# A two-layer language tower on one core: attention of the second layer with transposed projections and tiled score products

## The chip, the cores and the metric

One core of a Trainium2 chip runs the whole program. The time is device microseconds from launch to end. The kernel before was timed three times: 1739.6 us is the median, 1737.7 and 1741.88 us the ends.

## What is computed

16 sequences of 128 tokens pass through two layers of width 512: embedding, a state-space layer, a dense gated product with looked-up weights (stages A to C of the kernel), then attention and the router (stage D), then a mixture of experts with shared experts (stage E). The change lies in stage D alone. Its part of the reference, cut:

```python
x  = layernorm(h)                                   # h: (16, 128, 512)
qc = rmsnorm(x @ Wcq, g_q)                          # 192 wide
q_nope, q_rope = qc @ Wdq, qc @ Wdqr                # 16 heads x 32 ; 16 heads x 64
kvc = rmsnorm(x @ Wckv, g_kv)                       # 128 wide
k_nope, v = kvc @ Wdk, kvc @ Wdv                    # 16 heads x 32 each
k_rope = x @ Wkr                                    # 64 wide, the same for all heads
q = concat([q_nope, rope(q_rope)]); k = concat([k_nope, rope(k_rope)])      # 96 wide
attn = softmax(q @ k.T / sqrt(96))                  # 128 x 128, per head, no mask
h = h + (attn @ v) @ Wo
x3 = layernorm(h); logits = x3 @ router_w.T         # 64 experts, top 4; x3 goes to its expert slots
```

## The kernel before

Stage D works on pairs of sequences, eight pairs (`B // 2`), p = 0, 1 inside a pair. Everything is fp32. PSUM has eight banks: `A_AB` 0 to 3 are emptied by ACT (semaphores `act_full`, `act_free`), `V_AB` 4 to 7 by DVE (`dve_full`, `dve_free`). `attn(j, ...)` on each engine is one pair; pair 0 and pair 7 are written out, pairs 1 to 6 are a hardware loop (`e.Fori`).

For a pair TensorE (PE) does, in program order: the query projections (L1104 with 128 rows of latents, L1105 with the other 64, 512 columns each), keys and values (L1108, L1110), all with the tokens as the stationary side, so the results have tokens on partitions; the transposes of 16 heads of queries and of keys, 96 wide, for both sequences (`turn`, L766, copied by ACT into `qT`, `kT`); then the steps of `HEAD_STEPS`: "X" transposes the next pair's input, "S" makes the scores of four heads (L1144, one product over 96 rows per head), "C" the next pair's latents (L1078), "T" transposes the probabilities `pb`, "V" multiplies them with the values (L1159, 32 columns per head, the transposed probabilities stationary), "L" transposes the next pair's latents. Between them stand the router's steps of the pair before: `route_turn`, `route_logits` (L1193), `route_places` (L1201, L1202). At the end: transposes of the normalised output `ob` (into `oT`), and the output projection (L1175).

DVE turns the queries (L1890 to L1894: two products with cosine and sine from PSUM, and an addition into `qa`), copies keys into `ka` (L1897, L1867), finds the row maxima of the scores (L1909) and scales them (L1910), normalises (`ri`, L1927, L1929), adds to `hres` (L1939), and does the router's arithmetic (`route_x`, `route_choose`, `route_slots`). ACT copies PSUM banks (L1242) and takes exponentials with row sums (L1467, per head). POOL makes the inverse roots (L694, L696) and issues the scatters of routed rows (`scatter_pair`, L704: 16 indirect DMAs a pair). `link` on DVE waits for the end of the instruction before going on. Each stage ends with a barrier for all engines.

Of the kernel before, what the change touches and what calls it, by code (L numbers as in the profile page):

```python
# [18 lines left out]
I32 = mybir.dt.int32  # L19
# [36 lines left out]
C_N = C_META + 2 * E * CAP // P  # L56
ACC = B * P + CAP
# [41 lines left out]
def tower(nc, a, out, stop=None):  # L99
    with ExitStack() as ctx:  # L100
# [3 lines left out]
        def sbuf(scope, name, shape, dt=F32):  # L104
# [114 lines left out]
        islot = sbuf(s2, "islot", [P, 2, TOPK], I32)  # L219
        meta = sbuf(s2, "meta", [P, 2, TOPK, 2])  # L220
# [4 lines left out]
        wo = sbuf(s2, "wo", [P, KD, D])  # L225
        gqb = sbuf(s2, "gqb", [P, QL])
# [4 lines left out]
        qct = xa  # L231
        qa = sbuf(sd, "qa", [P, 2, H1, HQ])
        ka = sbuf(sd, "ka", [P, 2, H1, HQ])
        rt1 = sbuf(sd, "rt1", [P, 8, RD])
        rt2 = sbuf(sd, "rt2", [P, 8, RD])
        va = sbuf(sd, "va", [P, 2, D])

        qT, kT = (wreg[0:HQ, c:c + 2 * H1 * P].rearrange("p (s h t) -> p s h t", s=2, h=H1)
                  for c in (2 * KD * SHF, 2 * KD * SHF + 2 * H1 * P))
        mx = sbuf(sd, "mx", [P, 2, H1])  # L240
        nmx = sbuf(sd, "nmx", [P, 2, H1])
        rs = sbuf(sd, "rs", [P, 2, H1])
        ri = sbuf(sd, "ri", [P, 2, H1])
        pb = sbuf(sd, "pb", [P, 2, 2, D])
        pT = sbuf(sd, "pT", [P, 2, 2, D])

        qa_rows = qa[:].rearrange("p s h w -> p s (h w)")
        ob, oT, scratch = (qa_rows[:, :, c * D:(c + 1) * D] for c in range(3))
        oT = oT.rearrange("p s (a b) -> p s a b", a=KD)
# [5 lines left out]
        rwT = wreg[:, 2 * KD * SHF + 4 * H1 * P:2 * KD * SHF + 4 * H1 * P + KD * E].rearrange("p (k e) -> p k e", k=KD)  # L255
# [9 lines left out]
        hot = rt2[:].rearrange("p (s k) e -> p s k e", s=2)  # L265
# [46 lines left out]
        lat_in, lat_ready, rope_ready, mx_ready, o_ready = (  # L312
            sem(x) for x in ("lat_in", "lat_ready", "rope_ready", "mx_ready", "o_ready"))
# [52 lines left out]
        A_DN, V_DN, V_RN = 22, 6, 2  # L366
        A_S, V_S = A_D + B * A_DN, V_D + B * (V_DN + V_RN)

        def attention_rings(j):


            routed = 0 if isinstance(j, int) and j == 0 else j - 1
            early = 0 if isinstance(j, int) and j == B // 2 else 2
            return (Ring(A_AB, A_D + 3 * early + j * 2 * A_DN, early),
                    Ring(V_AB, V_D + early + j * 2 * V_DN + routed * 2 * V_RN, early))

        HEAD_STEPS = (("X", 0), ("S", 0), ("S", 1), ("C", 0), ("T", 0), ("S", 2), ("T", 1), ("V", 0), ("S", 3),
                      ("T", 2), ("V", 1), ("T", 3), ("V", 2), ("L", 0), ("V", 3))  # L380
# [34 lines left out]
        def score_places(last):  # L415

            k, places = 4 + 16, {}
            for what, g in HEAD_STEPS:
                if what == "S":
                    places[g] = k  # L420
                if what in "ST" or what == "X" and not last:
                    k += 2
                elif what == "L" and not last:
                    k += 4
            return places
# [7 lines left out]
        def _(e):  # L433
# [7 lines left out]
            for dst, src in ((emb[:], a["emb"]), (cst[:], a["consts"]), (nw[:], a["nw"].partition_broadcast(P))):  # L441
                e.dma_start(dst, src).then_inc(ld_0, 16)
# [34 lines left out]
            if stop != "B":  # L477
                barrier(e, 2)
                e.dma_start(wq3[:], a["wq3"]).then_inc(ld_q, 16)
                for dst, src in ((gqb[:], a["gq"].partition_broadcast(P)), (gkb[:], a["gkv"].partition_broadcast(P)),  # L480
# [64 lines left out]
        def _(e):  # L545
# [110 lines left out]
            def ffn(base, seen_x, nf, experts):  # L656
# [10 lines left out]
                if experts:  # L667
                    scatter_pair(B // 2 - 1, xr_last)
# [20 lines left out]
            if stop == "C":  # L689
                return  # L690
# [31 lines left out]
            def attn(j, ahead, route, scatter):  # L722
# [6 lines left out]
                if ahead:  # L729
                    powers_x(s, j + 1)  # L730
# [1403 lines left out]
```

## Time and profile before

| | |
|---|---|
| median of the timed runs | 1739.6 us |
| the profiled execution | 1726.4 us, its span 1724.6 us |
| PE busy | 1577.4 us, 91% of the span |
| DVE, ACT, POOL busy | 48%, 37%, 24% |
| mean granted TensorE clock | 0.919 |

The spans of pairs in stage D are read from the start of one pair's first query projection to the next one's. PE's busy time counts an instruction from start to its modelled end, so neighbours overlap; where a stretch of instructions is named by its first start and their number, the start of what follows gives the spacing.

### The profile page before, as it was taken

Reading aid. Unit: us, or ns where it says so; the run is one execution under the profiler, and the core shown is the slowest. Engines: PE = TensorE matmul, PEld = TensorE weight load, DVE = VectorE, ACT = ScalarE, POOL = GpSimd, SP = SyncE. Lnnn points to the kernel's source line nnn. Section 1 sums busy time; section 2 is a strip of 40 time slices with the busy share of each in tenths; the row PEclk is TensorE's granted clock in tenths of the full one; section 3 lists DMA queues with packets and bytes.
Section 4 is the critical chain, followed back from the end, with each engine's and each line's share of the span. In section 5 each row is a group of like instructions: output and inputs, shape, how many; then the busy total and the mean of one; then the engine's idle time right before and its main releaser. Section 6 shows DMA issues by size and latency. Waiting matters only on the chain.

```text
span 1724.6 us, 27002 instructions
## 1 busy us (share of the span) xinstructions
PE 1577.4 (91%) x8944; PEld 1111.6 (64%) x8944; DVE 826.6 (48%) x1671; ACT 637.5 (37%) x1496; POOL 418.1 (24%) x500
## 2 busy tenths in 40 slices
PE   5989999699999999799999999999965999999998
PEld 3545555487878878556856757658654866666677
DVE  5578897453313121335555555655544433232255
ACT  5666776233111111143643534535412322222121
POOL 3456775100000000001041431422435012112110
PEclk8688998699999999879998899998976999999999
DMA  4434444000000000310010100000001258888964
GB/s 168 165 100 134 144 145 61 6 1 1 0 1 1 1 1 1 109 79 1 2 50 1 48 31 10 24 11 7 10 6 63 76 151 250 265 245 257 271 195 138
DMA packets 68020, 139.07 MB, mean 81 GB/s; under 512 B 19136, under 2 KB 19648, under 8 KB 67136
## 3 DMA queue, kind: packets, MB, share of 16 engines
q1 hardware_dynamic: 53568, 112.51, 20.1%
q0 software_dynamic: 14336, 25.13, 6.1%
q8 instruction: 59, 0.97, 0.2%
q14 instruction: 57, 0.47, 0.1%
HBM read 99.09 MB, written 47.02 MB: 85 GB/s over the span
## 4 chain that ended last, share of the span: by engine, by line
PE 62%; issue 7%; POOL 4%; DVE 4%; ACT 2%; DMA 1%; POOLq 1%; DVEq 0%; SPq 0%; ACTq 0%
PE psum L927 37%; PE psum L766 6%; PE psum L1159 3%; PE psum L1175 3%; PE psum L971 3%; PE psum L1144 2%; PE psum L986 2%; POOL slots_x L704 2%; POOL slots_meta L704 1%; PE psum L1105 1%; PE psum L1104 1%; PE psum L1193 1%; PE psum L1078 1%; DMA rb<-in_rb 1%; DMA slots_meta<-meta,islot 1%
## 5 line engine op out<-in xcount | busy, mean ns | idle before, releaser
L1782 DVE TENSOR_TENSOR sg<-sg,psum 128x512 f32<-128x512 f32 (+1 forms) x76 | 52.3, 688 | 353.8 <-PE psum L927 353.6
L1378 ACT ACTIVATE sg<-psum 128x512 f32<-128x512 f32 (+1 forms) x76 | 45.5, 599 | 278.1 <-PE psum L927 278.1
L1261 ACT ACTIVATE qt<-mb,lutb,lutd 128x832 f32<-128x832 uint8 x140 | 142.3, 1070 | 5.0 <-DVE wreg L1574 3.6
L927 PE MATMUL psum<-xhi,whi 128*128 128x512 f32 (+1 forms) x352 | 140.3, 399 | 1.8 <-DVE xlo L1751 1.5
L927 PE MATMUL psum<-xhi,wlo 128*128 128x512 f32 (+1 forms) x352 | 139.6, 397 | 0.0
L927 PE MATMUL psum<-xlo,whi 128*128 128x512 f32 (+1 forms) x352 | 139.3, 396 | 0.0
L1242 ACT ACTIVATE hhi<-sg 128x512 fp32r<-128x512 f32 (+1 forms) x76 | 48.0, 632 | 197.1 <-DVE sg L1782 197.1
L1467 ACT ACTIVATE pb<-psum,nmx 128x128 f32<-128x128 f32 x256 | 90.1, 390 | 66.6 <-DVE nmx L1910 66.6
L927 PE MATMUL psum<-xhiS,shi 128*128 128x512 f32 x256 | 104.7, 409 | 1.6 <-DVE xlo L1751 1.5
L927 PE MATMUL psum<-xlo,shi 128*128 128x512 f32 x256 | 101.1, 395 | 0.0
L927 PE MATMUL psum<-xhiS,slo 128*128 128x512 f32 x256 | 100.9, 394 | 0.0
L661 POOL TENSOR_SCALAR veps<-mv 128x1 f32<-128x1 f32 x32 | 9.4, 293 | 366.8 <-DVE mv L1711 325.0
L694 POOL TENSOR_SCALAR veps<-mv 128x1 f32<-128x1 f32 x32 | 6.1, 191 | 375.5 <-DVE mv L1843 314.3
L853 PEld LDWEIGHTS psum<-xg,lg 64*64 64x64 f32 x2048 | 73.9, 151 | 32.8 <-issue 21.0
L835 PE MATMUL psum<-segr,cst 128*128 128x512 f32 x128 | 78.1, 697 | 17.2 <-ACT lg L1274 15.6
L1574 DVE COPY_PREDICATED qt<-psum,qt 128x832 f32<-128x832 uint8 x80 | 85.9, 1088 | 6.9 <-ACT qt L1261 2.6
L679 POOL DMA_INDIRECT acc<-yE,xix x32 | 50.2, 1569 | 142.5 <-DMA acc<-yE,xix 136.6
L853 PE MATMUL psum<-xg,lg 64*64 64x16 f32 x2048 | 83.0, 218 | 0.2
L873 PE MATMUL psum<-owT,yT 128*128 128x512 f32 x128 | 80.0, 782 | 1.6 <-ACT yT L1242 1.6
L927 PEld LDWEIGHTS psum<-xhi,whi 128*128 128x128 f32 (+1 forms) x352 | 65.8, 187 | 19.4 <-DVE xlo L1751 3.5
L927 PEld LDWEIGHTS psum<-xhi,wlo 128*128 128x128 f32 (+1 forms) x352 | 65.8, 187 | 16.8
L927 PEld LDWEIGHTS psum<-xlo,whi 128*128 128x128 f32 (+1 forms) x352 | 66.0, 187 | 16.4
(253 smaller groups left out, 3511.1 us busy)
## 6 DMA issues: line engine op xcount, KB each, us to landing
wE<-in_wexp SPq DMA_DIRECT2D x32, 1024.0 KB, 7.6
wE<-in_wexp SPq DMA_DIRECT2D x32, 512.0 KB, 5.2
acc<-zrow SPq DMA_DIRECT2D x33, 256.0 KB, 5.1
qi<-in_lutidx SPq DMA_DIRECT2D x20, 416.0 KB, 3.7
slots_x<-zrow SPq DMA_DIRECT2D x32, 256.0 KB, 4.5
xgE<-slots_x SPq DMA_DIRECT2D x32, 256.0 KB, 4.8
wE<-acc SPq DMA_DIRECT2D x32, 256.0 KB, 3.9
wreg<-in_shw SPq DMA_DIRECT2D x1, 4096.0 KB, 12.4
```

Of the source, the lines that this page charges most:

```text
L704: e.indirect_dma_start(dst, bass.IndirectOffsetOnAxis(ap=islot[:, p, k:k + 1], axis=0), src, None, bounds_check=E * CAP - 1, oob_is_err=Fa ...
L766: return e.transpose(dst, src, ident[0:w, 0:w])
L835: e.matmul(a_bank(("S", i, g)), cst[:, C_GT:C_GT + P], segr[:, g, :, :].rearrange("p a b -> p (a b)"), start=True, stop=True).then_inc(act ...
L853: t = e.matmul(psum[z, 4 + i % 2, c:c + HP], lg[z, g, h, :], xg[z, i % 2, c:c + HP], start=True, stop=True)
L873: t = e.matmul(ps, yT[:, k, :], owT[:, k, :], start=k == 0, stop=k == KD - 1)
L927: t = e.matmul(out, lhs[x], rhs[y], start=first and n == 0, stop=last and n == 2)
L971: t = e.matmul(ps[r], xgT[:, h, k, r], wE[:, h, x, 0:2 * D].rearrange("p (c k n) -> p k c n", c=2, k=KD)[:, k], start=k == 0, stop=k == KD ...
L1159: t = e.matmul(ob_ps[p][:, c:c + HD], pT[:, p, g % 2, h * P:(h + 1) * P], va[:, p, c:c + HD], start=True, stop=True)
L1261: e.activation(qt[:, t - 1, :] if t else wreg[:, chunk(n)], mb0[:, n % 2, :], ACT.Identity, scale=lutd[:, t:t + 1], bias=lutb[:, 2 * t:2 * ...
L1467: t = e.activation(pb[:, p, g % 2, h * P:(h + 1) * P], ps[:, h * P:(h + 1) * P], ACT.Exp, bias=nmx[:, p, hh:hh + 1], scale=SC, accum_out=r ...
L1574: e.copy_predicated(table(t), mask(b).bitcast(U8), table(u)).then_inc(sel_done, 1)
L1782: tt(sg[0:m, f % 2, :], sg[0:m, f % 2, :], ps[0:m, :], ALU.mult).then_inc(h_ready, 1)
```

## The change

Stages A, B, C and E stay as they are. In stage D:

- **Transposed projections.** Queries and plain keys are made with the weights as the stationary side and both sequences' latents (`qcT`, 256 columns) as the moving side, so they come out with head dimensions on partitions; the 64 transposes of `qa` and `ka` a pair are gone. The host orders the rotary weights by halves, so the two halves of a rotated head lie in two column blocks of the same partitions (`rope_queries`, `turn_queries`); its addition moves to POOL (`add_rope`). The factor 1/sqrt(96) goes into `gqb` once.
- **Row tiles.** The scores of four heads are made in four row tiles of 32 rows, each into its own bank (0 to 3), as three products per head (plain, first and second half of the rotary part) that accumulate. One `scores` makes all 16 heads of a sequence.
- **Column tiles.** `weigh` multiplies with 32 value columns stationary in four column tiles and 128 columns of `PT` moving; the output comes out transposed, so the transposes of `ob` are gone.
- **Row sums.** `rs` from ACT's exponentials, inverted by DVE, are repeated over 32 columns by POOL (`spread_sums`), transposed by PE (`turn_sums`), copied by ACT (`copy_sums`), and multiplied in by DVE (`normalize`).
- **Padded query weights.** The last 64 rows of `wdq` and `qcT` are zero, so the second product runs over 128 rows.
- **Orders.** All engines' orders are written out for the eight pairs with no hardware loop, staggered: pair j's softmax stands beside pair j+1's projections, pair j+2's input and pair j-1's router. The heads use two banks for ACT (4, 5) and two for DVE (6, 7). The copies of the router's transposes move from DVE to ACT; `meta` and `islot` get a second copy.

The core of the diff:

```diff
+            e.memset(qcT[QL - P:P, 1, :], 0.0).then_inc(pad_ready, 1)
+            e.memset(wdq[QL - P:P, 1, :], 0.0).then_inc(pad_ready, 1)
...
+            def spread_sums(j, p):
+                    e.wait_ge(ri_ready, 2 * j + p + 1)
+                    e.tensor_copy(rrep[:].rearrange("p (h w) -> p h w", w=HD),
+                                  ri[:, p, :].unsqueeze(2).to_broadcast([P, H1, HD])).then_inc(rrep_ready, 1)
+            def add_rope(n, g):
+                    e.wait_ge(turned_ready, 4 * n + g + 1)
+                    e.tensor_tensor(QR[:, g, :, :], rA[:, g % 2, :, :], rB[:, g % 2, :, :], ALU.add).then_inc(rope_ready, 1)
...
+            for j in range(-3, NP + 1):          # POOL
+                i, n = j - 1, j + 1
+                release(j - 3)
+                powers_route(s, i)
+                spread_sums(j, 0)
+                powers_latents(s, n)
+                scatter(j - 2, 0)
+                add_rope(n, 0)
+                add_rope(n, 1)
+                add_rope(n, 2)
+                spread_sums(j, 1)
+                add_rope(n, 3)
+                scatter(j - 2, 1)
+                powers_x(s, j + 3)
...
+            def queries(out, c):
+                e.matmul(out, wdq[:, 0, c:c + P], qcT[:, 0, :], start=True, stop=False)
+                return e.matmul(out, wdq[:, 1, c:c + P], qcT[:, 1, :], start=False, stop=True)
...
+            def scores(j, p):
+                    if p == 0:
+                        e.wait_ge(rope_ready, 4 * (j + 1))
+                    if j or p:
+                        e.wait_ge(s_free, 4 * (2 * j + p))
+                    for g in range(4):
+                        for c, (q, k) in enumerate(((QN[:, g, z], KN[:, g, z]), (QR[:, g, 0, z], KR[:, 0, z]), (QR[:, g, 1, z], KR[:, 1, z]))):
+                            for b in range(4):
+                                r = slice(32 * b, 32 * b + 32)
+                                t = e.matmul(psum[:, b, g * P:(g + 1) * P], q[r], k[r], start=c == 0, stop=c == 2)
...
+            def weigh(j, p):
+                    for g in range(4):
+                        for b in range(4):
+                            c = (4 * g + b) * HD
+                            t = e.matmul(o[32 * b:32 * b + 32, z], va[:, p, c:c + HD], PT[:, b, z], start=True, stop=True)
...
+            for j in range(-2, NP + 1):          # PE
+                scores(j, 0)
+                turn_sums(i, 1)
+                weigh(i, 1)
+                values(j, 0)
+                values(j, 1)
+                project_o(i, 1)
+                turn_p(j, 0, 0)
+                latents(n, 0)
+                turn_p(j, 0, 1)
+                latents(n, 1)
+                turn_p(j, 0, 2)
+                turn_p(j, 0, 3)
+                scores(j, 1)
+                route_turn(i, 0)
+                route_turn(i, 1)
+                turn_sums(j, 0)
+                weigh(j, 0)
+                turn_latents(n)
+                route_logits(i)
+                turn_p(j, 1, 0)
+                rope_queries(n, 0)
+                plain_queries(n, 0)
+                rope_queries(n, 1)
+                rope_queries(n, 2)
+                rope_keys(n)
+                plain_keys(n, 0)
+                rope_queries(n, 3)
+                turn_p(j, 1, 1)
+                plain_keys(n, 1)
+                project_o(j, 0)
+                plain_queries(n, 1)
+                route_places(i)
+                turn_p(j, 1, 2)
+                turn_p(j, 1, 3)
+                turn_x(j + 2, 0)
+                turn_x(j + 2, 1)
...
+            for j in range(-3, NP + 2):          # DVE
+                maxima(j, 0, 0)
+                maxima(j, 0, 1)
+                normalize(i, 1)
+                maxima(j, 0, 2)
+                route_slots(j - 2)
+                maxima(j, 0, 3)
+                add_o(i, 1)
+                route_stats(i)
+                latents(n, 0)
+                latents(n, 1)
+                invert_sums(j, 0)
+                route_x(i)
+                turn_keys(n)
+                norm_x(j + 2)
+                maxima(j, 1, 0)
+                norm_latents(n)
+                normalize(j, 0)
+                maxima(j, 1, 1)
+                maxima(j, 1, 2)
+                route_take(i)
+                maxima(j, 1, 3)
+                turn_queries(n, 0)
+                route_max(i)
+                turn_queries(n, 1)
+                turn_queries(n, 2)
+                route_choose(i)
+                turn_queries(n, 3)
+                add_o(j, 0)
+                invert_sums(j, 1)
+                norm_stats(j + 3)
+                route_take_places(i)
```

ACT's order interleaves the four `softmax` of a sequence (each four exponentials) with the copies in the same manner.

## Rows read from the trace of the kernel before

**Rows 1.** The page: busy time and share of each engine, the scores' products.
```profile
PE 1577.4 (91%) x8944; PEld 1111.6 (64%) x8944; DVE 826.6 (48%) x1671; ACT 637.5 (37%) x1496; POOL 418.1 (24%) x500
```

**Rows 2.** Windows of stage D; the column after POOL's is the granted clock.
```profile
733.00:801.00 68.00, 66.22 (x311) 41.91 (x312) 24.99 (x58) 31.62 (x113) 3.09 (x7) 0.85 0.12 50
1006.50:1073.80 67.30, 63.02 (x343) 44.80 (x342) 39.08 (x101) 31.11 (x112) 20.45 (x28) 0.95 0.07 26
1050.70:1057.00 6.30, 6.30 (x33) 6.30 (x32) 2.69 (x8) 4.66 (x24) 1.80 (x4) 0.50 0.00 0
```

**Rows 3.** PE in order of time in one pair: start, us, line, count, idle before.
```profile
1006.54 1.02 PE L1104 MATMUL psum<-wdq,xa 128*128 128x512 f32 x2
...
1008.55 1.13 PE L1104 MATMUL psum<-wdq,xa 128*128 128x512 f32 x2
...
1022.63 1.91 PE L766 MATMUL psum<-cst,qa 128*96 128x128 f32 x16
1024.37 1.91 PE L766 MATMUL psum<-cst,ka 128*96 128x128 f32 x16
...
1032.45 3.74 PE L1144 MATMUL psum<-wreg 96*128 96x128 f32 x32
1036.03 5.33 PE L1078 MATMUL psum<-wq,xT 128*128 128x384 f32 x16
...
1047.54 1.97 PE L1193 MATMUL psum<-wreg,x3T 128*128 128x64 f32 x16 [1.78 <-DVE x3T L1962]
...
1062.13 1.87 PE L1159 MATMUL psum<-va,pT 128*128 128x32 f32 x16
1063.84 0.41 PE L1201 MATMUL psum<-msk,cst 128*128 128x64 f32 x2
...
1066.88 7.10 PE L1175 MATMUL psum<-wo,qa 128*128 128x512 f32 x16
1073.83 1.02 PE L1104 MATMUL psum<-wdq,xa 128*128 128x512 f32 x2
```

**Rows 4.** PE in order of time where stages B and E use tiles.
```profile
130.65 1.11 PE L853 MATMUL psum<-xg,lg 64*64 64x16 f32 x32
131.69 0.70 PE L873 MATMUL psum<-owT,yT 128*128 128x512 f32 x1
...
1408.20 1.08 PE L986 MATMUL psum<-wE,hE 128*64 128x512 f32 x4
1409.20 1.95 PE L971 MATMUL psum<-wE,xgT 128*64 128x256 f32 x16
```

**Rows 5.** ACT in order of time: sixteen exponentials, and ten copies in a row.
```profile
1034.84 0.37 ACT L1467 ACTIVATE pb<-psum,nmx 128x128 f32<-128x128 f32 x1 [1.26 <-DVE nmx L1910]
1039.99 0.45 ACT L1467 ACTIVATE pb<-psum,nmx 128x128 f32<-128x128 f32 x1
1023.41 4.97 ACT L1242 ACTIVATE wreg<-psum 96x512 f32<-96x512 f32 x10
```

**Rows 6.** DVE in order of time: a rotation's addition behind its linked wait.
```profile
1018.05 0.69 DVE L1894 TENSOR_TENSOR qa<-rt 128x512 f32<-128x512 f32 x1 [0.24 <-DVE rt L1892]
```

**Rows 7.** POOL in order of time: two products of 512 columns.
```profile
246.21 2.04 POOL L595 TENSOR_TENSOR segr<-small,cst 128x512 f32<-128x512 f32 x2
```

**Rows 8.** The chain in order of time, at stage D's start and end.
```profile
733.50 2.05 PE psum L1104 x2
766.14 1.88 PE psum L1144 x16
...
1284.47 0.97 POOL slots_meta L704
1285.74 0.97 POOL slots_x L704
...
1294.68 2.09 DMA slots_meta<-meta,islot
1296.89 9.22 POOLq L332
```

More of the change, by code:

```diff
@@ L413, in gate_and_up @@
                 yield x[:, c * KD * width:(c + 1) * KD * width].rearrange("p (k n) -> p k n", k=KD)[:, :, f * P:f * P + m]
[L415 to L425, printed above, removed]
         NSH = SHF // P
@@ new lines, in powers_latents, with powers_route @@
+            def powers_latents(s, n):
+                if ok(n):
+                    for p in range(2):
+                        powers(s, rr[:, p, :], rv2[:, p, :], ssd2[:, p, :], ms_ready,
+                               1 + 2 * n + p + 1, rstdl_ready, EPS_RMS)
+            def powers_route(s, i):
+                if ok(i):
+                    for p in (2, 3):
+                        powers(s, rstd[:, p:p + 1], veps[:, p:p + 1], mv[:, p, 1:2], var3_ready,
+                               2 * i + p - 1, rstd3_ready, EPS_LN)
@@ L750, in _ @@
+            base = s.now()
             barrier(e, 3)
@@ new lines, in plain_queries, with plain_keys @@
+            def plain_queries(n, c):
+                if ok(n):
+                    ps = a_bank(("QN", n, c))
+                    for g in range(2):
+                        t = queries(ps[:, g * 2 * P:(g + 1) * 2 * P], (2 * c + g) * P)
+                    t.then_inc(act_full, 1)
+            def plain_keys(n, c):
+                if ok(n):
+                    copied(("TL", n, 1))
+                    ps = a_bank(("KN", n, c))
+                    for g in range(2):
+                        z = (2 * c + g) * P
+                        t = e.matmul(ps[:, g * 2 * P:(g + 1) * 2 * P], wdkv[:, z:z + P], qcT[:, 2, :], start=True, stop=True)
+                    t.then_inc(act_full, 1)
@@ new lines, in values, with rope_keys @@
+            def values(j, p):
+                if ok(j):
+                    copied(("TL", j, 1))
+                    e.matmul(a_bank(("V", j, p)), qcT[:, 2, p * P:(p + 1) * P], wdkv[:, D:2 * D],
+                             start=True, stop=True).then_inc(act_full, 1)
+            def rope_keys(n):
+                if ok(n):
+                    e.wait_ge(kr_ready, n + 1)
+                    ps = a_bank(("KR", n))
+                    for r in range(2):
+                        for p in range(2):
+                            t = turn(ps[:, (2 * r + p) * P:(2 * r + p + 1) * P], krep[:, p, r, :])
+                    t.then_inc(act_full, 1)
@@ L2040, in _ @@
+            base = stc[0].now()
             barrier(e, 3)
```

819 lines of the change are left out of this document (392 added, 427 removed).

## The prediction

> **What bounds the kernel now.** I read the page first: TensorE is busy 91% of the span, no other engine half of it [rows 1]. The change touches stage D only, so the windows by pair come next: a middle pair takes 67.3 us, with PE busy 63.0, DVE 39.1, ACT 31.1 and POOL 20.5 [rows 2]. PE bounds the stage, and the reader is to see how little is left outside it. PE in order of time then gives the price of each kind of work by spacing [rows 3], the tiled products of other stages give what tiles do [rows 4], and the chain gives the two ends of the stage [rows 8].
>
> **Prices at the full clock**, as spacing of one instruction (each fp32 product is two). 512 columns: 16 in 6.95 us, 0.434 (L1175), so 256 columns 0.217. 384 columns: 0.324 (L1078, 5.18 before its next). Transposes: 16 in 1.74, 0.109. Scores: 0.112 (L1144). A 128-column weight load with only 32 columns moving is no cheaper: 16 in 1.71, 0.107 (L1159). Four query instructions over 128 and 64 rows take 2.02 to 2.1 instead of 4 x 0.434 = 1.74: 0.35 for two changes of the row count, 0.17 a change [rows 3].
>
> **PE before, a pair:** queries 12.6; keys and values 3.8; 64 transposes of heads 7.0; scores 7.2; latents 5.2; the other 62 transposes 6.8; values' product 6.8; logits 1.8; places 0.9; output 6.95. Sum 59.1. The span has 8.2 more: 3.2 because 6.3 us ran at half clock [rows 2], and about 5 of waits, of which one is the 1.78 before L1193 [rows 3].
>
> **PE after, a pair.** Queries: 12 blocks x 2 halves x 2 = 48 at 0.217, 10.4. The padding keeps the row count at 128, so the changes go; its extra rows cost no columns. Keys 8 at 0.217, values 4 at 0.434, 3.5 together. Output 6.95, latents 5.2, logits 1.8, places 0.9 stay. Transposes: 32 of probabilities, 8 inputs, 8 router, 8 sums, 6 latents, 4 rotary keys, 66 at 0.109, 7.2.
> The tiled products have no row of their own kind. Scores are 2 x 16 x 3 x 2 = 192 instructions, values' product 64. Bounds: serial, 0.107 each, as a 128-column load costs whatever moves; fully side by side, a quarter, 0.027. The nearest rows are two 64x64 tiles: 32 products with 64-column loads in 1.04 us, 0.0325 [rows 4], where the load rule from L1159 would give 0.053 each in series; and two column tiles: four 512-column products in 1.00 instead of 1.74. Both show two tiles running nearly twice as fast as one. I take 0.030, between a perfect quarter and the smallest spacing seen: scores 5.8, values' product 1.9. Eight changes of tile shape at 0.17: 1.4. Sum 45.1, 14.0 less than before.
>
> The trace's 0.0325 is a two-tile figure, and a rule speaks against carrying it on. The Trainium skill (TensorE: Matmul & The Clock Gate, LDWEIGHTS) says a load of weights lasts by its columns and not by its rows, so that 32x128 costs as much as 128x128; if loads of different row tiles queued, scores would cost the 0.107 each of the serial bound. The same page (Part 3) reports 3.07 times for four row tiles of 512 columns, which is an estimate of 0.035 here, 6.7 us in place of 5.8. The trace agrees with overlap for two tiles; for four row tiles no row shows it.
>
> **Work moved to the others.** DVE: 39.1 less 8 scalings 1.6, four rotary additions 2.8, key copies 2.7 and router copies 1.3, plus copies of rotary keys 0.6: 31 busy. About 24 linked steps add 0.24 each [rows 6]: 37 us occupied. ACT: 31.1 less 16 copies at 0.5 [rows 5], plus five: 26. POOL: 20.5 plus four additions at 1.02 [rows 7] and two spreads of at most that: 27 busy, 32 with the gaps between scatters (16 at 1.27 [rows 8]). All are below 45, so they are covered if the orders fit; uncovered, each us of them counts on all seven full pairs.
>
> **Do the orders fit?** I walk one period from the start of `scores(j,0)`. Scores end at 3.2; DVE takes maxima, ACT starts at 3.9; four softmax at 4 x 0.34 [rows 5] with two value copies and one more between end at 12.3. PE meanwhile has sums, the other sequence's product, values and output to 9.7, then transposes and latents to 16.8, so `scores(j,1)` finds its banks free. DVE's add, router statistics, latents, `route_x`, keys and `norm_x` run to 21.6; only then comes `maxima(j,1,0)`, then `norm_latents` at 23.5. PE, at `turn_latents` by 22.7, waits about 1 us: this wait is new, and behind it in PE's queue stand logits and all projections. The eight projection blocks then pace with DVE's rotations (1.6 each). DVE ends `turn_queries(n,3)` at 40.9, `add_o` at 42.0, inverts at 42.3; POOL, which must do `spread_sums(j,1)` ahead of `add_rope(n,3)`, ends at 44.5; PE reaches the next scores at 45 to 46. The margin is under 1 us: PE and the DVE-POOL loop are nearly equally long. POOL's second half of scatters (10.2) then lies before `powers_route`, needed at 15: covered. Period 46 with that 1 us wait, plus 3 for half-clock stretches as in the pair before (3.2) and slips between two nearly equal loops: **49 us**.
>
> **The ends of stage D.** The first projections start at 733.5 as before, behind the same loads, and the clock is low: the window's 0.85 over 68 us means 20 us at half clock [rows 2]. 56 projections at 0.217 and some transposes, 13 us of work, take 22: `scores(0,0)` at 756 instead of 766 [rows 8]. Pair 7's iteration has no projections: about 29 us; then output, statistics and router roots come at 43.5, 16 scatters take 20.5, the last landing 2.1 and the drain 9.2 [rows 8]: 75 us from the pair's start. The drain stays: the order at the end of POOL is the same. End of stage D: 756 + 7 x 49 + 75 = 1174 instead of 1306: 132 us less. The router's last transposes and the weight load after the barrier are as before, so stage E follows unchanged. Written-out loops remove waits named "issue" and bring instruction loading; stages B and E are written out for PE and show 0.0325 spacing, so I cost it at nothing; if it failed it would be in the period.
>
> 1726.4 - 132 = 1594.4. The median stands to the profiled execution as 1739.6 to 1726.4 (1.0076): **1607 us**.
>
> **Rivals.**
> 1. *DVE or POOL becomes the bound.* The same chain with the margin of 1 us; each linked wait 0.1 longer over 60 steps makes 55 us: +42, 1636, median 1649. For it: the walk's DVE end at 45. Against: DVE is busy 31 of 49.
> 2. *Row tiles load in series, or the products do not go to tiles side by side.* Scores at 0.107: 20.5 instead of 5.8, +14.7 a pair, less 2.5 of waits then hidden: eight times 12.2, +97: 1692, median 1704. For it: L1159, and the page's rule above. Against: two tiles in rows 4.
> 3. *Slower than before.* The same serial loads, and PE's clock at half in the score phases, as it was around L1159 for 6.3 us of the pair [rows 2]: 0.21 each, 41 instead of 5.8, +35 a pair, +280: median about 1890. It decides from 0.116 us per score instruction: 192 x (0.116 - 0.030) x 8 = 132, the whole gain. It asks for more than series at full clock.
> 4. *Quicker.* No half clock and no slips: 45 us, -28, median 1579.
>
> **How the numbers follow.** Forecast 0.62 (periods 46 to 52, 1585 to 1630), rival 1 0.14, rival 2 0.11, rival 3 0.05, rival 4 0.08. The range reaches below rival 4 for a perfect quarter (scores 5.1, and a shorter start) and up over rival 1, short of rival 2: 1570 to 1690. Faster 0.94 (all but rival 3 and a corner of 2), within 0.2% 0.01, slower 0.05. 0.2% is about what a measurement of this kernel can tell from no change.
>
> **What would show it.** Spacing of score instructions 0.027 to 0.035 (right) or 0.107 (rival 2); queries' 48 at 0.217; pair to pair 46 to 52; the wait of PE before `turn_latents` about 1 us, and none before `scores(j,0)` by `rope_ready`; stage D's end near 1174; the 9 us drain still there. Wrong if PE's idle time a pair is above 6 us, or if the ends cost more than 75 and 23.

## The result, and the profile after

| | before | after |
|---|---|---|
| median of the timed runs | 1740.7 us (4 runs, 1737.7 to 1746.1) | 1553.5 us (4 runs, 1552.8 to 1554.4) |
| the profiled execution | 1726.4 us | 1554.4 us, its span 1552.6 us |
| mean granted TensorE clock in it | 0.919 | 0.937 |
| stage D in it | 733 to 1306 us | 737 to 1134 us |

The ratio of the medians is 0.8936, interval 0.8896 to 0.8975: 187 us less, where 133 less was forecast. The time lies 17 us below the low end of the range. Stage E lasts 418.6 us in both (1306.0 to 1724.6, and 1134.0 to 1552.6). Stage D is 176 us shorter and its first projections start 4 us later, which makes the 172 us between the two profiled executions.

The page of after answers to [rows 1]. PE is as busy a share as before, of a shorter span; POOL alone has more to do.

```profile
PE 1416.1 (91%) x9712; PEld 1019.7 (66%) x9712; DVE 765.7 (49%) x1544; ACT 594.8 (38%) x1384; POOL 473.4 (30%) x550
```

The windows of after: start to the first scores, the first pair, two middle pairs, the end of stage D. Columns as in [rows 2]: length, busy time of PE, PEld, DVE, ACT and POOL with counts, granted clock.

```profile
737.00:753.12 16.12, 15.76 (x68) 13.29 (x69) 7.05 (x16) 3.52 (x7) 5.85 (x7) 0.87 0.41 174
753.12:792.57 39.45, 36.48 (x363) 27.78 (x362) 18.83 (x45) 24.65 (x94) 10.31 (x16) 1.00 0.01 2
883.25:928.62 45.37, 44.59 (x439) 34.14 (x439) 31.27 (x85) 25.59 (x99) 27.59 (x35) 1.00 0.14 48
928.62:973.99 45.37, 44.59 (x440) 34.14 (x439) 31.29 (x85) 25.59 (x99) 27.64 (x35) 1.00 0.12 44
1100.00:1134.00 34.00, 7.80 (x32) 6.70 (x32) 10.20 (x38) 1.78 (x4) 19.20 (x22) 0.54 0.04 9
```

The reader is to see three things: a middle pair takes 45.4 us and PE is busy for all but 0.8 of them; the clock is 1.00 there, where it was 0.95 in [rows 2]; and the last 34 us have PE nearly idle, with POOL issuing scatters.

PE in order of time inside one pair of after (start, duration, line, count, idle before it). The scores' 96 instructions start at 883.25 and what follows them at 886.14: 2.89 us, 0.030 each. The values' products start at 886.73, the next work at 887.74: 32 in 1.01, 0.032 each. The only two waits that the view gives for the pair are the two brackets.

```profile
883.25 2.96 PE L1195 MATMUL psum<-wreg 32*128 32x128 f32 x96
886.14 0.66 PE L793 MATMUL psum<-cst,rrep 128*128 128x128 f32 x4
886.73 1.08 PE L1215 MATMUL psum<-wreg,va 128*32 128x128 f32 x32
887.74 1.98 PE L1171 MATMUL psum<-wdkv,qcT 128*128 128x512 f32 x4
...
904.39 0.63 PE L793 MATMUL psum<-cst,rrep 128*128 128x128 f32 x4 [0.40 <-ACT x3T L1322]
...
908.95 0.60 PE L1138 MATMUL psum<-qcT,wdq 128*128 128x256 f32 x2
909.38 0.59 PE L1139 MATMUL psum<-qcT,wdq 128*128 128x256 f32 x2
...
927.57 1.12 PE L793 MATMUL psum<-cst,xa 128*128 128x128 f32 x8 [0.34 <-ACT wreg L1322]
```

### The profile page after: what moved, and what is told of

Read it like the earlier page. It is cut to its first block, busy times and chain, and to the rows that moved or that the text cites. A ratio compares the mean times of both kernels' runs of the same rounds, so it can differ in the third digit from the quotient of the medians.

```text
span 1552.6 us, 25677 instructions
## 1 busy us (share of the span) xinstructions
PE 1416.1 (91%) x9712; PEld 1019.7 (66%) x9712; DVE 765.7 (49%) x1544; ACT 594.8 (38%) x1384; POOL 473.4 (30%) x550
## 3 DMA queue, kind: packets, MB, share of 16 engines
q8 instruction: 78, 1.28, 0.3%
## 4 chain that ended last, share of the span: by engine, by line
PE 69%; issue 2%; DVE 2%; ACT 2%; POOL 1%; POOLq 1%; DMA 1%; SPq 0%; DVEq 0%; ACTq 0%
PE psum L954 41%; PE psum L793 5%; PE psum L998 4%; PE psum L1231 3%; PE psum L1138 3%; PE psum L1139 3%; PE psum L1195 2%; PE psum L1120 2%; PE psum L1013 2%; POOLq L346 1%; PE psum L1165 1%; PE psum L1171 1%; PE psum L1215 1%; DMA rb<-in_rb 1%; PE psum L1251 1%
## 5 line engine op out<-in xcount | busy, mean ns | idle before, releaser
L671 POOL TENSOR_SCALAR veps<-mv 128x1 f32<-128x1 f32 x32 | 9.1, 284 | 365.6 <-DVE mv L1829 318.1
L1322 ACT ACTIVATE wreg<-psum 128x512 f32<-128x512 f32 x104 | 61.4, 600 | 112.6 <-PE psum L1139 55.0
```

The costliest lines, as they stand in the source:

```text
L1322: return e.activation(dst, src, ACT.Copy)
```

## Where the 187 us come from

Each timed run has its time and its mean granted clock. With half the clock as the only other level, time multiplied by mean clock is what the run would take at the full clock, and the rest is what half clock costs it. It is an estimate, since it counts waits at half clock as slowed too, but the runs of before bear it out: they spread from 1722.9 us at clock 0.923 to 1755.4 us at 0.903, which both give 1585 to 1590 us at the full clock.

| | time, clock | at the full clock | cost of half clock |
|---|---|---|---|
| before, profiled | 1726.4, 0.919 | 1587 | 140 |
| before, a run near the median | 1743.2, 0.910 | 1586 | 157 |
| after, profiled | 1554.4, 0.937 | 1456 | 98 |
| before, loops written out | 1683.2, 0.932 | 1569 | 114 |

The profiled execution of the kernel with its loops written out is the longest of its five runs (1702.8 us at 0.919, 1565 at the full clock); the table has the one at their median.

So between the profiled executions some 130 us went at the full clock and 42 more came back from the clock; between medians the second part is near 60. Of these 60, 43 come back already when nothing but the loops is written out (157 to 114).

Stage D alone, by the same measure: before, 573 us at 0.90 hold 57 of half clock, 15 of them in its last 30 us (clock 0.50); after, 397 us at 0.96 hold 16, nearly all in the last 34, where PE is nearly idle. The forecast had kept about 30 us of half clock that the kernel after does not have: 3 in each of seven pairs, and 22 us for 13 us of work ahead of the first scores. That the 130 us at the full clock come so near to its 132 in stage D is luck: it also had some 15 us of full-clock work too much, in the first pair, the last two and the period.

## The experiments

**Waits or clock: the kernel before with its loops written out.**

```diff
-            with e.Fori(1, B // 2 - 1) as j:
+            for j in range(1, B // 2 - 1):
```

(and likewise POOL's, `e.Fori(2, NP - 1)`; PE, ACT, DVE and POOL have one each in stage D)

> The kernel before with the hardware loop over pairs 1 to 6 of stage D written out on all engines, nothing else. Theory A (the prediction's): the loop costs nothing where PE bounds; time and profiled time stay as before, near 1740 and 1726, pairs 65 to 71 us apart. Theory B: the loop costs time in unprofiled runs that the profile does not show (the median of before lies 14 us over its profiled execution, that of the changed kernel lies on it): the median falls by about 14 us to 1726 while the profiled time stays. Theory C: the loop also costs in the profile: pairs shorten by 1 us or more each.

Measured: 1683.2 us, ratio 0.968 (0.960 to 0.976). Three windows of its profiled execution (1702.8 us), the last two from scores to scores:

```profile
764.00:826.00 62.00, 60.71 (x334) 41.92 (x333) 28.32 (x65) 34.12 (x118) 4.96 (x12) 0.97 0.00 1
825.30:887.10 61.80, 61.50 (x344) 43.03 (x343) 38.22 (x101) 30.73 (x113) 19.22 (x26) 0.97 0.08 30
887.10:958.36 71.26, 71.03 (x345) 52.04 (x343) 38.29 (x101) 31.10 (x113) 21.47 (x29) 0.83 0.08 30
```

Six pairs took 61.8, 71.3, 61.8, 71.2, 60.6 and 61.0 us, at 0.97, 0.83, 0.97, 0.83, 1.00 and 1.00; in the kernel before five took 67.0 to 71.4 at 0.90 to 0.95. PE's waits per pair fell from about 4 us (1.8, 1.3 and 1.0) to 0.2. Here is how half clock begins in the pair of 71.3 us: four rows in a row without a bracket; the 16 scores at 897.67 last 1.95 and the same 16 at 904.33 3.73; likewise L1159 goes from 1.92 to 3.46.

```profile
897.67 1.95 PE L1144 MATMUL psum<-wreg 96*128 96x128 f32 x16
...
900.73 2.00 PE L1193 MATMUL psum<-wreg,x3T 128*128 128x64 f32 x16 [0.23 <-DVE x3T L1962]
902.57 1.92 PE L1159 MATMUL psum<-va,pT 128*128 128x32 f32 x16
904.33 3.73 PE L1144 MATMUL psum<-wreg 96*128 96x128 f32 x16
907.85 1.91 PE L766 MATMUL psum<-cst,pb 128*128 128x128 f32 x8
909.55 3.46 PE L1159 MATMUL psum<-va,pT 128*128 128x32 f32 x16
...
925.92 8.29 PE L1175 MATMUL psum<-wo,qa 128*128 128x512 f32 x16
```

Two readings follow. Writing out the hardware loops, of all engines together, is worth some 17 us at the full clock (1586 against 1569) and about 40 by the clock; I had written-out loops at nothing. And PE had been busy for over 50 us, with one wait of 0.23, when the clock halved; it stayed at half for 24 us, with PE busy throughout. The Trainium skill (TensorE: Matmul & The Clock Gate, What's actually happening) describes half clock as the state that idleness brings and activity lifts; these rows do not agree, and the measurement decides.

**Does a short wait bring half clock? Two kernels.** In the kernel before, `x3T` is copied by DVE ahead of the rotary key work, which takes PE's 1.8 us wait for it away:

```diff
+            def turn_keys():
                 for p in range(2):
...
                         if not last:
                             latents(rv)
                         if route:
                             route_turned(rv)
+                        if not last:
+                            turn_keys()
```

(`turn_keys` is the second half of `latents`, the rotary keys of both sequences)

> The kernel before with one reordering on DVE: the copies of the router's transposes (which PE waits 1.78 us for ahead of L1193) go ahead of the rotary key work. Theory A (half clock comes from that idle time of PE): the wait goes, and with it the 6.3 us at half clock in each routed pair: 1.8 + 3.2 = 5 us for 7 pairs, -35 us, and a granted clock of 1.0 in the middle pairs. Theory B (half clock comes from the kind of work, the values' product and transposes): only 1.8 us a pair, -12 us, and the clock still falls near L1159.

Measured: 1730.6 us, ratio 0.9955 (0.9905 to 1.0004), no difference that could be told. PE in order of time around L1193, which had waited 1.78 for `x3T` [rows 3], and the window over some three pairs:

```profile
919.37 1.97 PE L1193 MATMUL psum<-wreg,x3T 128*128 128x64 f32 x16 [0.25 <-issue]
924.64 1.16 PE L1144 MATMUL psum<-wreg 96*128 96x128 f32 x8 [1.55 <-ACT pb L1467]
```

```profile
840.00:1070.00 230.00, 219.38 (x1138) 161.61 (x1137) 127.69 (x336) 102.65 (x385) 63.30 (x88) 0.88 0.07 26
```

The wait is gone, and another for ACT's exponentials stands in part in its place (1.55 here, 0.5 and 0.8 in two other pairs). The window's clock is 0.88, but this execution is the longest of its ten (1744.8 us at 0.907); the runs near the median have 0.914, where the kernel before has 0.910. So the clock is hardly better, and this kernel does not separate cleanly.

In the kernel after, `turn_latents` goes ahead of `turn_sums` and `weigh`, which puts a wait in every pair (ACT's copies and the order of the banks follow suit):

```diff
+                turn_latents(n)
                 turn_sums(j, 0)
                 weigh(j, 0)
-                turn_latents(n)
```

> The changed kernel with turn_latents put ahead of turn_sums and weigh on PE (and the copies and bank places on ACT to match), so that PE waits about 2 us for lat_ready in each pair. Theory A (idle time brings half clock): period 45.35 + 2 of idle + about 3 of half clock = 50, +33 us in all, 1587. Theory B (idle costs only itself): 47.4, +14 us, 1568.

Measured: 1572.3 us, ratio 0.9045 (0.897 to 0.912), 19 us more than after. PE in order of time, and the window over five pairs:

```profile
911.36 0.87 PE L793 MATMUL psum<-cst,lat 128*128 128x128 f32 x6 [2.08 <-DVE lat L2004]
912.84 0.63 PE L793 MATMUL psum<-cst,rrep 128*128 128x128 f32 x4 [0.61 <-ACT qcT L1322]
```

```profile
840.00:1070.00 230.00, 215.86 (x2155) 165.19 (x2153) 146.48 (x403) 125.92 (x484) 126.21 (x154) 1.00 0.10 33
```

Waits of 2.1 and 0.6 us a pair cost 2.4 us a pair (47.8 against 45.4), and in this window the clock stays 1.00. Outside it the same trace has three stretches at half clock, of 3 to 4 us each. Two begin within 1 us behind the wait for `lat` (its ends are at 767.07 and 814.63), the third behind a wait of 1.26 that the kernel after has too, at full clock. The second of them, in windows of 2 us:

```profile
812.00:814.00 2.00, 0.58 (x6) 0.34 (x4) 2.00 (x6) 1.08 (x2) 0.38 (x1) 1.00 0.00 0
814.00:816.00 2.00, 1.20 (x6) 0.80 (x6) 0.57 (x2) 0.56 (x3) 0.00 (x0) 0.76 0.00 0
816.00:818.00 2.00, 1.77 (x20) 1.43 (x24) 0.00 (x0) 0.94 (x4) 0.00 (x0) 0.50 0.04 8
```

The kernel of the plain scores below, whose PE waits 1.7 to 2.1 us for `lat`, has two more such stretches. The six other variants of the kernel after, and that kernel itself, have none between 758 and 1095 us. So of 14 waits of about 2 us four were followed by half clock within 2 us, and the traces without such a wait have none there. A wait of this size mostly costs only its own length, but it seems to bring half clock now and then. It is not needed for it, since in the unrolled kernel the clock halves without one. The theory that the waits of before brought its half clock is right at most in part, and how much is theirs stays open.

**Which work does half clock hang on? Two kernels that leave out part of the computation.** From the kernel before with its loops written out, three quarters of the values' products are left out in the first:

```diff
-                            for h in range(4):
+                            for h in range(4 if g == 3 else 0):
```

> The kernel before with its loop written out, leaving out three quarters of the values' product (L1159, 32 columns moving against 128-column loads): 24 of 32 heads a pair, 48 instructions, 5.1 us at full clock. Theory A (this work brings the half clock): in the profile all middle pairs run at 1.0 and are 61 - 5 = 56 us apart. Theory B (the other work of that stretch, score products and transposes, brings it): some pairs still show 0.83 to 0.97 and are up to 66 us apart.

and three of four transposes of query and key heads in the second:

```diff
                             for h in range(4):
-                                t = turn(ps[0:HQ, h * P:(h + 1) * P], src[:, p, 4 * g + h, :])
+                                if h == 3:
+                                    t = turn(ps[0:HQ, h * P:(h + 1) * P], src[:, p, 4 * g + h, :])
```

> The kernel before with its loops written out, with three of four transposes of the query and key heads left out (96 of 128 PE instructions; a part of the computation is missing): asks whether the dense run of transposes brings the half clock that follows it. With the loops written out alone the median was 1683 and the windows of a pair showed clocks of 0.97, 0.83, 0.97, 0.83, 1.00, 1.00. 128 transposes a pair at 0.109 are 14 us there, so 10.5 us a pair go if PE stays the bound, 84 in all. Theory A (the transposes bring it): clock 1.00 in every pair, 1683 - 84 - about 25 for the clock = 1575. Theory B (something else of the pair brings it): pairs at 0.85 to 0.95 remain, at most 84 us less, 1600 or more; and if the copies of ACT pace these banks in place of PE, less gain than that and PE waits on them.

Measured: 1682.7 us (0.9648, 0.9583 to 0.9714) without the values' products, pairs of 60.0 to 64.2 us from scores to scores at 0.92 to 0.97, where PE now waits some 3 us a pair for ACT's exponentials; and 1702.0 us (0.9791, 0.9716 to 0.9866) without the transposes, 19 us above the median with them. That expectation counted double: the trace has 64 such transposes a pair, so 48 of 0.109, 5.2 us, were left out, 42 in all and not 84. Four pairs of the second took 62 to 63 us, all at 0.93 or 0.94. Its PE in order of time shows why nothing was gained:

```profile
892.02 0.31 PE L766 MATMUL psum<-cst,qa 128*96 128x128 f32 x1 [0.36 <-ACT va L1243]
892.59 0.71 PE L766 MATMUL psum<-cst,ka 128*96 128x128 f32 x2 [0.26 <-ACT wreg L1243]
...
894.54 1.82 PE L766 MATMUL psum<-cst,qa 128*96 128x128 f32 x4 [0.27 <-ACT wreg L1243]
896.48 1.82 PE L766 MATMUL psum<-cst,ka 128*96 128x128 f32 x4
898.43 1.94 PE L766 MATMUL psum<-cst,xa 128*128 128x128 f32 x8
900.16 4.49 PE L1145 MATMUL psum<-wreg 96*128 96x128 f32 x32
```

With four transposes a bank PE was level with ACT's copies; with one it waits for them. Then the clock is low as well: eight transposes at 898.43 take 1.94, where at the full clock they take 1.04, and half clock reaches into the scores. At the full clock the two kernels would take 1552 and 1554 us, some 15 less than with all their work, but half clock costs them 130 and 148 where it cost 114. Neither kind of work alone brings the half clock: with most of either left out it remains. Both kernels have new waits of PE, though, so they do not show what the clock does when the work goes and PE stays as busy. A stretch in which PE does little between short waits has it too. What decides is left open.

**Side by side in row tiles: the order of the scores' products.** Same instructions, but the three products of a head follow each other in one tile:

```diff
-                        for c, (q, k) in enumerate(((QN[:, g, z], KN[:, g, z]), (QR[:, g, 0, z], KR[:, 0, z]), (QR[:, g, 1, z], KR[:, 1, z]))):
-                            for b in range(4):
-                                r = slice(32 * b, 32 * b + 32)
+                        for b in range(4):
+                            r = slice(32 * b, 32 * b + 32)
+                            for c, (q, k) in enumerate(((QN[:, g, z], KN[:, g, z]), (QR[:, g, 0, z], KR[:, 0, z]), (QR[:, g, 1, z], KR[:, 1, z]))):
```

> The changed kernel with the order of the score products turned: the three products of one head, all in one row tile, follow each other, instead of going round the four tiles. Work is the same. Theory A (0.030 per instruction comes from four tiles running side by side, and same-tile neighbours wait for each other): spacing rises to near 0.09, scores from 2.9 to 8 or 9 us a sequence, +11 us a pair, about 1640. Theory B (a 32-row product is cheap by itself, or the queue reorders over six instructions): the spacing stays at 0.030 and the time at 1553.

Measured: 1603.8 us (two runs), ratio 0.9206 (0.9131 to 0.9281), 50 us more; a pair takes 51.1.

```profile
847.88 5.89 PE L1195 MATMUL psum<-wreg 32*128 32x128 f32 x96
```

Each product now takes 0.061, twice the 0.030 of after: 192 x 0.030 = 5.8 us a pair, the whole difference in the period. In this order neighbours lie in one row tile and also add into the same outputs of one bank; this run does not tell the two apart. The Trainium skill (TensorE: Matmul & The Clock Gate, LDWEIGHTS) has a weight load last by its columns whatever its rows; the same page (Part 3, The mechanism) lets loads for another row group run ahead. The trace agrees with both: a load's own record lasts 187 ns for 32 rows and 192 for 96 (L1144 before), and side by side the loads did not set the time, since four row tiles give 0.107 / 0.030, 3.6 times the speed of an untiled product. The page's own 3.07, an estimate of 0.035 each, would have been 1 us a pair too much.

**And in column tiles.**

```diff
-                    for g in range(4):
-                        for b in range(4):
+                    for b in range(4):
+                        for g in range(4):
```

> The kernel after, with the values' product ordered by column tile: the four products of one column tile follow each other, where before each went to another tile than its predecessor. The scores in that order took 0.061 instead of 0.030 each. Theory A (neighbours in different tiles overlap, column tiles like row tiles): 64 instructions a pair at 0.061 instead of 0.031, 1.9 us a pair, 15 us in all: 1568. Theory B (the 0.031 comes from loading only 32 columns of weights, whatever the tile): no change, 1553. Theory C (in series the full 0.107 each): 4.9 us a pair, 39 us: 1592.

Measured: 1571.1 us, ratio 0.9046 (0.8976 to 0.9115), 18 us more, a pair 48.0.

```profile
888.29 2.46 PE L1215 MATMUL psum<-wreg,va 128*32 128x128 f32 x32
890.68 1.55 PE L1171 MATMUL psum<-wdkv,qcT 128*128 128x512 f32 x3
```

32 in 2.39, 0.075 each and not 0.032. Here all products go to one bank in either order, so it is the tile that counts: the column tiles' speed too comes mostly from neighbours in different tiles, and less from loading 32 columns alone; the size was 0.075 where 0.061 was expected.

**The padding.** The second query product over the 64 rows that are not zero:

```diff
-                return e.matmul(out, wdq[:, 1, c:c + P], qcT[:, 1, :], start=False, stop=True)
+                return e.matmul(out, wdq[0:QL - P, 1, c:c + P], qcT[0:QL - P, 1, :], start=False, stop=True)
```

> The changed kernel with the second query product over 64 rows instead of 128 with zeros. Theory A (PE is dense, a change of the row count costs 0.17 us): 12 blocks a pair with two changes each, 0.35, make 4.2 us a pair, 8 times: +33 us, 1587. Theory B (the change of row count is hidden with 256-column products, since a load of the next weights lies beside them): within 5 us of 1553.

Measured: 1598.8 us, ratio 0.9179 (0.912 to 0.9239), 45 us more, a pair 49.9. PE in order of time:

```profile
934.69 0.70 PE L1138 MATMUL psum<-qcT,wdq 128*128 128x256 f32 x2
935.32 0.70 PE L1139 MATMUL psum<-qcT,wdq 64*128 64x256 f32 x2
935.94 0.70 PE L1138 MATMUL psum<-qcT,wdq 128*128 128x256 f32 x2
```

A group of two over 128 or over 64 rows starts every 0.63, instead of every 0.43 in after: 0.19 a change of the row count here, 24 changes a pair, 4.6 us. The 0.17 read from [rows 3] was right in kind and a little low.

The periods hold 32 of the 45 us. Another 12 lie ahead of the first scores, and they are mostly the clock's. There PE is busy without a gap in both kernels; here it has half clock until 756 us, in after until 741:

```profile
736.00:756.00 20.00, 20.00 (x39) 9.41 (x39) 4.06 (x9) 1.19 (x2) 2.77 (x3) 0.50 0.31 132
```

The kernel before and its four variants, which alternate 128 and 64 rows too, have half clock there until 750 to 752 us; after and its seven variants with padded rows have it only until 737 to 743. So at the stage's start alternating rows go with a clock that stays at half longer under a busy PE. In the middle pairs of this kernel they do not: the clock is 1.00 in all of them.

**How near is the next bound? Two kernels.** The rotary additions go back from POOL to DVE:

```diff
-                    e.sem_inc(turned_ready, 1)
...
+                    tt(QR[:, g, :, :], rA[:, g % 2, :, :], rB[:, g % 2, :, :], ALU.add).then_inc(rope_ready, 1)
```

> The kernel after, with the rotary additions on DVE, as in the kernel before, and not on POOL: DVE has four instructions of about 0.69 us and four linked waits of 0.24 more a pair, 3.7 us; POOL has 5.1 us less. Theory A (PE bounds, the loop is 1.8 us shorter): the last addition comes 3.7 us later by DVE and 1.3 earlier by POOL, 2.4 against a margin of 1.8, so 0.6 us a pair, 5 us in all: 1558. Theory B (DVE's chain is the bound in hiding, as my rival 1 had it): the whole 3.7 us a pair, 30 us: 1583. Theory C (room everywhere): no change, 1553.

Measured: 1553.5 us, ratio 0.8944 (0.8875 to 0.9013): no change. A pair:

```profile
878.91:924.28 45.37, 44.59 (x439) 34.14 (x438) 33.06 (x89) 25.59 (x99) 22.49 (x30) 1.00 0.13 48
```

The last addition ends at 920.1 for scores at 924.3, 4.2 us ahead; on POOL it ended 1.8 ahead (926.8 for 928.6), because the handover and `spread_sums` stand before it. Theory A had 0.6 us a pair more; theory C, room everywhere, is what came. That part of the change, then, brings no time.

The two rotary products of the scores left out, 3.85 us of PE a pair:

```diff
-                        for c, (q, k) in enumerate(((QN[:, g, z], KN[:, g, z]), (QR[:, g, 0, z], KR[:, 0, z]), (QR[:, g, 1, z], KR[:, 1, z]))):
+                        for c, (q, k) in enumerate(((QN[:, g, z], KN[:, g, z]),)):
```

> The kernel after, with the two rotary products of the scores left out (a part of the computation is missing): PE has 128 instructions of 0.030 us less a pair, 3.85 us, and nothing else changes but the scores' arrival. It measures the distance to the next bound. Theory A (the loop through DVE, POOL and the rotary additions is nearly as long as PE's list: the last addition ended 1.8 us before the scores needed it): the period falls from 45.35 to about 43.5 only and a wait of PE for the POOL addition of 2 us a pair appears; 8 x 1.85 = 15 us less, about 1539. Theory B (the others have ample room, since their loop starts from the scores too and moves with them): the period falls by the whole 3.85 to 41.5, 31 us less, about 1523, without a new wait.

Measured: 1543.3 us, ratio 0.8876 (0.8806 to 0.8946). Four of the six middle pairs take 43.55 us; one takes 46.9 with a stretch of half clock (0.93), the sixth, with less to do, 41.5. The period is what theory A said, but the wait stands elsewhere:

```profile
856.93 0.88 PE L793 MATMUL psum<-cst,lat 128*128 128x128 f32 x6 [1.74 <-DVE lat L2004]
```

It is the wait before `turn_latents` that the prediction had named. In the kernel after, DVE's last write of `lat` and PE's `turn_latents` are these:

```profile
905.66 0.34 DVE L2004 SCALAR_TENSOR_TENSOR lat<-lat,rr,gkb 128x128 f32<-128x128 f32 x1
906.06 0.88 PE L793 MATMUL psum<-cst,lat 128*128 128x128 f32 x6
```

DVE ends 22.75 us after the scores' start at 883.25, and PE begins at 22.8: it arrives just as `lat` is ready, so there is no room. With the plain scores `lat` is ready after 20.9 us, since DVE's chain up to it holds only one of the two sequences' scores, and PE, which is rid of both, arrives earlier than that and waits. So PE and DVE's chain are level in the kernel after: of 3.85 us taken from PE, only 1.8 come off the period.

**The end of stage D.** The scatters of the last but one pair are moved behind the barrier, into stage E (and left out of stage D's last round).

```diff
+                    scatter(NP - 2, 0)
+                    scatter(NP - 2, 1)
                     scatter(NP - 1, 0)
```

> The changed kernel with the scatters of pair 6 moved from the end of stage D behind the barrier into stage E, ahead of those of pair 7. Stage D then ends with DVE's slots near 1122 instead of with POOL's scatters and their drain at 1135; the first expert load goes out later, near 1172, still before its use near 1210: 13 us less, 1540. Rival: the drain at the barrier (9 us) or the later loads take the gain back: 1549 to 1560.

Measured: 1553.0 us, ratio 0.8925 (0.885 to 0.9): no gain. Stage D ended at 1122 instead of 1134, but 32 scatters then stood on POOL ahead of the roots for stage E's second group of inputs. DVE and PE in order of time:

```profile
1170.80 0.55 DVE L1838 TENSOR_SCALAR xn<-hres,mv,rstd 128x512 f32<-128x512 f32 x1 [18.88 <-POOL rstd L673]
```

```profile
1173.98 0.80 PE L958 MATMUL psum<-shi,hhi 128*128 128x512 f32 x1 [10.49 <-DVE slo L1826]
```

DVE waited 18.9 us for `rstd`, and PE 10.5 for DVE: the 12 us came back as a wait.

Then only the scatters of the last but one pair stand there, and the last pair's are put between those roots, after the first and the fourth:

```diff
+                        if experts and first and f in (0, 3):
+                            scatter(NP - 1, f // 3)
```

> As a_tail, but in stage E the scatters of pair 6 go first, and those of pair 7 after the inverse roots of steps 0 and 3 of the first group, so that DVE's next normalisation no longer waits 19 us behind 32 scatters on POOL. The gain of 13 us that a_tail won at the barrier and lost again in that wait should stay: 1540, and no PE wait over 3 us in the first group. Rival: the loads of the first experts, held until all scatters have landed (about 1188), come late for their use near 1209: some of the 13 us lost again.

Measured: 1541.1 us, ratio 0.8845 (0.8801 to 0.8889), 12.4 us less than after. PE at the border of the stages, of after and of this kernel:

```profile
1117.45 0.63 PE L1260 MATMUL psum<-cum,cst 128*128 128x64 f32 x2
1139.04 1.94 PE L793 MATMUL psum<-cst,xn 128*128 128x128 f32 x8 [20.96 <-DVE xn L1834]
```

```profile
1118.52 0.64 PE L1264 MATMUL psum<-cum,cst 128*128 128x64 f32 x2
1126.70 1.94 PE L797 MATMUL psum<-cst,xn 128*128 128x128 f32 x8 [7.55 <-DVE xn L1838]
```

A wait of 21.0 became one of 7.6. This version beats both kernels; in after, POOL's last scatters (to 1124.9) and the drain behind them (to about 1134) had been on the path, as the prediction's last term said.

## Where the prediction was wrong, and what was right

The main mechanism was right, and the time lies outside the range because of terms around it. PE bounds the stage before and after; its own sum for a pair, 45.1 us, was measured as 44.6 busy and 45.4 from pair to pair.

| step | forecast | measured |
|---|---|---|
| a score product in row tiles | 0.030 | 0.030 |
| a values' product in column tiles | 0.030 | 0.032 |
| a query product of 256 columns | 0.217 | 0.216 |
| waits of PE in a pair | 1 before `turn_latents` | at most 0.1 there; 0.4 and 0.3 at other places |
| half clock and slips in a pair | 3 | 0 |
| DVE, POOL busy in a pair | 31, 27 | 31.3, 27.6 |
| first scores | 756 (projections from 733.5) | 753.1 (projections from 737.0) |
| first pair | 49 | 39.4 |
| six pairs after it | 49 each | 45.4 each, the last of them 43.8 |
| from the last pair's first scores to the end | 75 | 71 |
| end of stage D | 1174 | 1134 |
| from the profiled execution to the median | x 1.0076 | x 0.9994 |

The 54 us between 1607 and 1553 come apart by the table: 18 from five pairs of 3.6 us too much, 5 from the sixth, 9.5 from the first pair, 4 from the end, 3 from the start, 13 from the factor.

**The term that failed** is the "plus 3 for half-clock stretches as in the pair before (3.2) and slips". It was carried over from one pair of before, without a reason why the new list of work should keep it. Measured is 0: the clock of after is 1.00 from 741 us to beyond the last pair's start. Seven times 3 is 21 of the 54 us, the largest single part. Half clock ahead of the first scores was over-priced in the same way, 22 us for 13 us of work where the same work took 16. The 1 us wait beside it was nearly right: the walk had `lat` at 23.5 and PE there at 22.7, measured are 22.75 and 22.8. That the half clock goes was in rival 4, at 0.08 and 28 us; its 4 us a pair was about right for the six pairs after the first (24 against 23 measured), its chance was not, and no case priced it together with the ends and the factor.

**The first pair** has less than a period: in its stretch PE is busy 36.5 us, since the router and the output of a pair before it do not exist. The prediction left the missing work out of the last pair and not out of the first, nor out of the one before the last, which transposes no further input.

**The factor** was a property of the kernel before as well. Its median lay over its profiled execution since its runs differ by the share of half clock (0.923 to 0.903), and the profiled one was among the better. Middle pairs of after are at the full clock, so it has little left to differ in: its four runs lie within 1.6 us. Multiplying by the old ratio added 13 us for a spread that the kernel after does not have.

**Written-out loops** at nothing is the second term that failed: the loops written out alone are worth 56 us by the ratio, 39 of it clock. The sum had this partly in "about 5 of waits", which it counted as gone, so that it cost the total only through the clock.

The rivals: a bound by DVE or POOL did not come, and with the additions on DVE there were 4 us of room ahead of the scores. At `turn_latents`, though, DVE and PE are level, so rival 1 was near. Row tiles in series fell by 0.030; the order of products shows how near it was, since tile by tile doubles the price. Slower than before would have needed 0.116 a product at half clock, and there was neither.

Not settled is what brings half clock in the kernel before. Waits of about 2 us are sometimes followed by it, but it comes without them too; the values' products and the head transposes are not its sole causes; alternating row counts go with it at the stage's start and not in middle pairs. Of the 60 us of it by which before and after differ at the medians, 43 go when the loops alone are written out. That the kernel after is rid of it is shown, and why is not.

## What to carry to other kernels

Try written-out loops by themselves before costing anything else with them. Split the time of before into a full-clock part and the loss by half clock, with the clocks of several runs, before costing a change: the two parts follow different rules, and a loss of the second kind must not be carried over as a constant, nor the ratio of median to profile that comes from it. Small products in row or column tiles pay in full only if neighbours in program order lie in different tiles, and a change of the row count between neighbours is a cost of its own. Work at the end of a stage is worth moving over the barrier only if it goes behind what the next stage waits for, as the two versions of the scatters show.

## What the runs showed of the hardware

- Four 32-row tiles with 128-column loads: 0.030 us a product next to other tiles, 0.061 next to the same tile and bank, where one untiled product is 0.107 to 0.112 [rows 3]. Column tiles of 32: 0.032 and 0.075.
- Alternating 128 and 64 rows costs 0.19 us a change at 256 columns; with 64 rows of zeros in its place a product takes the same 0.216 as any other.
- At the stage's start, with PE busy without a gap, half clock lasted until 756 us with alternating row counts and until 741 with padded ones.
- The clock halved in a stretch in which PE had waited once, for 0.23 us. In two other kernels 4 of 14 waits of about 2 us were followed by half clock within 2 us, and 10 were not.
- 16 indirect DMAs take POOL 1.27 to 1.28 us each, and the barrier behind them ends some 9 us after the last of them.
